# Attention stage: side work dealt out over the fills, rows of maxima issued by ScalarE, first load's q side waiting for q stores only

## The diff under test

- The row DMAs move from SyncE's queue to ScalarE's (`act_row`), behind the first exponential of the third head of each group; SyncE keeps stores and loads only, and the load of group 1 also waits for the row of group 2 of the batch before.
- The transpose of the maxima moves from behind the head into it, between its second and third fill.
- The stores count on one semaphore for each side: in the first load the query side waits for the six query stores, the key side for the six key stores.
- Side work of VectorE and ScalarE, which stood in blocks between heads, is dealt out one piece after a fill, and much of it stands up to one head (some two) later than before. `tiles`, `steps`, `fs`, `ns` and `k` in the helpers pick one piece of the old loops.

```diff
-        stored = signal("stored", 16 * N_STORES)
+        stored = [signal(f"stored{side}", 16 * N_STORES // 2) for side in range(2)]
...
-                if h % GROUP == 1 and not (last and h + GROUP > HEADS):
-
-                    g = h // GROUP
-                    if g:
-                        pe.wait_ge(*oe(i, g))
-                    else:
-                        pe.wait_ge(*(neg(i, N_SHIFT) if first else oe(i - 1, NG)))
-                    pe_turn_max(pe, *((i, g + 1) if g + 1 < NG else (i + 1, 0)))
+                    if f == 1 and h % GROUP == 1 and not (last and h + GROUP > HEADS):
+
+                        g = h // GROUP
+                        if g:
+                            pe.wait_ge(*oe(i, g))
+                        else:
+                            pe.wait_ge(*(neg(i, N_SHIFT) if first else oe(i - 1, NG)))
+                        pe_turn_max(pe, *((i, g + 1) if g + 1 < NG else (i + 1, 0)))
...
-                if h == 11 and not first:
+                if h == 12 and not first:
...
-                if h == 15 and norm:
-                    dve_max(dve, i + 1, h + AHEAD - HEADS, (0, 1))
-                    dve_hT_lo(dve, i + 2)
-                    dve_max(dve, i + 1, h + AHEAD - HEADS, (2,))
-                elif h + AHEAD < HEADS:
-                    dve_max(dve, i, h + AHEAD)
-                elif not last:
-                    dve_max(dve, i + 1, h + AHEAD - HEADS)
-                if h % GROUP == 1 and not (last and h + GROUP > HEADS):
-                    g = h // GROUP
-                    dve_neg_max(dve, *((i, g + 1) if g + 1 < NG else (i + 1, 0)))
-                if h in (0, 1) and not last:
-                    for n in range(2):
-                        dve_qk_rest(dve, i + 1, 2 * h + n)
-                if h == 4 and not first:
-                    dve_normal(dve, i - 1, 3, SIDE_B)
-                if h == 6 and not first:
-                    dve_o_lo(dve, i - 1)
-                if h == 7:
-                    dve_normal(dve, i, 0, SIDE_B)
-                if h == 10:
-                    dve_normal(dve, i, 1, SIDE_A)
-                    if not first:
+                for f in range(3):
+                    if h + AHEAD < HEADS:
+                        dve_max(dve, i, h + AHEAD, (f,))
+                    elif not last:
+                        dve_max(dve, i + 1, h + AHEAD - HEADS, (f,))
+                    if f == 2 and h % GROUP == 1 and not (last and h + GROUP > HEADS):
+                        g = h // GROUP
+                        dve_neg_max(dve, *((i, g + 1) if g + 1 < NG else (i + 1, 0)))
+                    if h == 1 and f < 2 and not last:
+                        dve_qk_rest(dve, i + 1, f)
+                    if h == 2 and f > 0 and not last:
+                        dve_qk_rest(dve, i + 1, 1 + f)
+                    if (h, f) == (5, 0) and not first:
+                        dve_normal(dve, i - 1, 3, SIDE_B)
+                    if h == 6 and f > 0 and not first:
+                        dve_o_lo(dve, i - 1, (f - 1,))
+                    if (h, f) == (8, 0):
+                        dve_normal(dve, i, 0, SIDE_B)
+                    if h == 8 and f > 0 and norm:
+                        dve_stats(dve, i + 2, (2 * f - 2, 2 * f - 1))
+                    if (h, f) == (9, 0) and norm:
+                        dve_moments(dve, i + 2)
+                    if (h, f) == (11, 0):
+                        dve_normal(dve, i, 1, SIDE_A)
+                    if (h, f) == (11, 1) and not first:
                         dve_add(dve, i - 1, 0)
-                if h == 11 and not first:
-                    dve_add(dve, i - 1, 1)
-                if h == 8 and norm:
-                    dve_stats(dve, i + 2)
-                if h == 12 and norm:
-                    dve_norm(dve, i + 2)
-                if h == 13:
-                    dve_normal(dve, i, 2, SIDE_A)
+                    if (h, f) == (13, 0) and not first:
+                        dve_add(dve, i - 1, 1)
+                    if h == 12 and f > 0 and norm:
+                        dve_norm(dve, i + 2, False, (2 * f - 2, 2 * f - 1))
+                    if (h, f) == (14, 0):
+                        dve_normal(dve, i, 2, SIDE_A)
+                    if h == 15 and f in (0, 2) and norm:
+                        dve_hT_lo(dve, i + 2, (f // 2,))
...
+        def act_exp(act, b, h, f, first):
+
+
+            if f == 0:
+                g = h // GROUP - (1 if h % GROUP == 0 else 0)
+                if g > 0:
+                    act.wait_ge(*pv(b, g))
+                elif not first:
+                    act.wait_ge(*pv(b - 1, NG + g))
+            w = (512, 512, 256)[f]
+            act.wait_ge(*stp(b, 3 * h + f + 1))
+            act.activation(probs[:, slot(h), 512 * f:512 * f + w], bank(f)[:, 0:w], ACT.Exp).then_inc(ex.sem, 1)
+
+        def act_row(act, b, g):
+            act.wait_ge(*neg(b, N_SHIFT * (g + 1)))
+            for j in range(N_SHIFT):
+                act.dma_start(q_stack[STACK + j:STACK + j + 1, GROUP * g:GROUP * (g + 1), :].rearrange(
+                    "a h (q p) -> a (h q) p", p=P), neg_top[:, j, :]).then_inc(row[g].sem, 16)
...
         def act_qk(act, b, n):
             act.wait_ge(*qp(b, n + 1))
-            if n == 0 and not (isinstance(b, int) and b == 0):
-                act.wait_ge(*stored(b - 1, stored.per))
+            if n % 2 == 0 and not (isinstance(b, int) and b == 0):
+                act.wait_ge(*stored[n // 2](b - 1, stored[0].per))
...
-                act_exp(act, i, h, first)
-                if h % GROUP == 0 and not (first and h == 0):
-                    act_keep_oT(act, *((i, h // GROUP - 1) if h else (i - 1, NG - 1)))
-                if h in (0, 1) and not last:
-                    for n in range(2):
-                        act_qk(act, i + 1, 2 * h + n)
-                    for n in range(2):
-                        act_qk2(act, i + 1, 2 * h + n)
-                if h == 3 and not last:
-                    act_values(act, i + 1)
-                if h == 6 and not first:
-                    act_o_hi(act, i - 1)
-                if h in (8, 9) and not first:
-                    act_delta(act, i - 1, h - 8)
-                if h == 14 and turn:
-                    act_hT(act, i + 2)
+                for f in range(3):
+                    act_exp(act, i, h, f, first)
+                    if f == 2 and h % GROUP == 0 and not (first and h == 0):
+                        act_keep_oT(act, *((i, h // GROUP - 1) if h else (i - 1, NG - 1)))
+                    if h == 1 and not last:
+                        if f < 2:
+                            act_qk(act, i + 1, f)
+                        else:
+                            act_qk2(act, i + 1, 0)
+                    if f == 0 and h % GROUP == 2 and not (last and h + GROUP > HEADS):
+                        g = h // GROUP
+                        act_row(act, *((i, g + 1) if g + 1 < NG else (i + 1, 0)))
+                    if h == 2 and f < 2 and not last:
+                        if f == 0:
+                            act_qk2(act, i + 1, 1)
+                        act_qk(act, i + 1, 2 + f)
+                    if h == 3 and f < 2 and not last:
+                        act_qk2(act, i + 1, 2 + f)
+                    if h == 4 and f < 2 and not last:
+                        act_values(act, i + 1, (f,))
+                    if h == 6 and f < 2 and not first:
+                        act_o_hi(act, i - 1, (f,))
+                    if h in (9, 10) and f == 0 and not first:
+                        act_delta(act, i - 1, h - 9)
+                    if turn:
+                        if (h, f) == (14, 1):
+                            act_hT(act, i + 2, 0)
+                        if (h, f) == (14, 2):
+                            act_hT_hi(act, i + 2, 0)
+                        if (h, f) == (15, 0):
+                            act_hT(act, i + 2, 1)
+                        if (h, f) == (15, 1):
+                            act_hT_hi(act, i + 2, 1)
...
-                                 qk_parts[side][:, j, m, :]).then_inc(stored.sem, 16)
+                                 qk_parts[side][:, j, m, :]).then_inc(stored[side].sem, 16)
 
         def sp_load(sp, b, g):
             if not (isinstance(b, int) and b == 0):
                 sp.wait_ge(*stp(b - 1, 3 * GROUP * (g + 1)))
-            if g == 0:
-                sp.wait_ge(*stored(b, stored.per))
+            if g == 1 and not (isinstance(b, int) and b == 0):
+                sp.wait_ge(*row[2](b - 1, row[2].per))
             for side, n, parts in LOADS:
+                if g == 0 and n[0] == 0:
+                    sp.wait_ge(*stored[side](b, stored[0].per))
                 src = parts_dram[side, parts, :, GROUP * g:GROUP * (g + 1), :]
                 if src.shape[0] == 1 and n[1] - n[0] > 1:
                     src = src.to_broadcast([n[1] - n[0], HD, GROUP, T])
```

(102 more changed lines are left out.)

## What the kernel has to compute

```python
qkv = (x @ w_qkv).reshape(Bx, Tx, 3, H, HD)          # 16 heads of 16 channels
scores = jnp.einsum('bhqd,bhkd->bhqk', q, k) * SCALE
scores = jnp.where(causal, scores, -jnp.inf)
geo_bias = q_proj[..., :, None] * k_proj[..., None, :]
scores = scores + head_scales[None, :, None, None] * geo_bias
attn = jax.nn.softmax(scores, axis=-1)
out = jnp.einsum('bhqk,bhkd->bhqd', attn, v)
return out.reshape(Bx, Tx, Cx) @ w_out
```

## Baseline

| what | value |
|---|---|
| median of 3 runs | 2698.3 us (2697.41 to 2700.79) |
| profiled execution: its own time, its span | 2689.7 us, 2687.9 us |
| PE busy, whole span | 2297.5 us (85%) |
| DVE, ACT, POOL busy, whole span | 1619.2, 1319.7, 483.9 us |
| attention, 1160 to 2160 us: PE, DVE, ACT, POOL busy | 871.40, 630.28, 541.03, 97.98 us of 1000 |
| the same stretch: granted TensorE clock, DMA share, GB/s | 0.96, 0.29, 72 |
| one batch in the middle, 1484 to 1547 us: PE, DVE, ACT busy | 55.06, 41.02, 34.60 us of 63 |

### Profiler output for the unedited kernel

The page is one execution under the profiler, slowest core; times in us unless marked ns, Lnnn a source line. Parts: engine busy times, 40 slices in busy tenths (PEclk is TensorE's granted clock), DMA queues, the critical chain, the costliest instruction groups (busy, mean ns, idle before and its releaser), DMA issues. The chain is left out here.

```text
span 2687.9 us, 45298 instructions
## 1 busy us (share of the span) xinstructions
PE 2297.5 (85%) x15010; PEld 1685.1 (63%) x15010; DVE 1619.2 (60%) x3537; ACT 1319.7 (49%) x2260; POOL 483.9 (18%) x397
## 2 busy tenths in 40 slices
PE   7999999999699997378888888888888875169997
PEld 6666666666588886245555555555555565158996
DVE  4667766765454443456666666666666655766664
ACT  3555565555455556235555555555555543034442
POOL 0011011100011116100000011111000022036664
PEclk8999999999799997679999999999999987579998
DMA  4200000000100000222322232233322228245542
GB/s 112 87 0 0 0 0 0 0 0 0 32 0 0 0 0 24 67 70 74 78 73 72 71 80 72 72 75 78 81 73 71 49 87 279 52 127 124 127 93 32
DMA packets 122975, 156.64 MB, mean 58 GB/s; under 512 B 26896, under 2 KB 104096, under 8 KB 122784
## 3 DMA queue, kind: packets, MB, share of 16 engines
q1 hardware_dynamic: 108576, 130.38, 17.7%
q0 software_dynamic: 14336, 25.44, 4.8%
HBM read 96.26 MB, written 58.98 MB: 58 GB/s over the span
## 5 line engine op out<-in xcount | busy, mean ns | idle before, releaser
L1483 DVE TENSOR_REDUCE at_top<-psum 128x1 f32<-128x512 f32 (+3 forms) x1024 | 446.7, 483 | 302.4 <-PE psum L1259 301.8
L1610 ACT ACTIVATE at_probs<-psum 128x512 f32<-128x512 f32 (+1 forms) x768 | 365.8, 530 | 347.8 <-PE psum L1277 345.5
L1257 PE MATMUL psum<-at_k_stack,at_q_stack 96*128 96x512 bf16 (+3 forms) x1024 | 296.1, 316 | 127.4 <-DMA at_k_stack<-qk_parts 71.9
L1275 PE MATMUL psum<-at_q_stack,at_k_stack 98*128 98x512 bf16 (+3 forms) x1024 | 289.9, 310 | 23.5 <-ACT at_probs L1610 16.8
L1257 PEld LDWEIGHTS psum<-at_k_stack,at_q_stack 96*128 96x128 bf16 x1024 | 103.3, 101 | 228.4 <-DVE at_top L1483 101.7
L1259 PE MATMUL psum<-at_mask_q,at_ident_b 128*128 128x128 bf16 x1024 | 206.9, 228 | 0.0
L1277 PE MATMUL psum<-at_mask_k,at_ident_b 128*128 128x128 bf16 x1024 | 202.9, 224 | 0.0
L1275 PEld LDWEIGHTS psum<-at_q_stack,at_k_stack 98*128 98x128 bf16 x1024 | 102.8, 100 | 116.3 <-issue 44.7
L1293 PE MATMUL psum<-at_probs,at_values 128*32 128x512 f32 (+3 forms) x2048 | 151.1, 436 | 0.9 <-ACT at_probs L1610 0.9
L2334 POOL DMA_INDIRECT out<-ex_result,slot_tokens x64 | 119.6, 1869 | 103.8 <-DVE ex_result L2466 89.2
L2512 ACT ACTIVATE ex_mid<-psum,ex_b_up 128x512 f32<-128x512 f32 x96 | 66.2, 690 | 106.2 <-PE psum L61 104.1
(11 more groups left out here) (401 smaller groups left out, 5896.5 us busy)
## 6 DMA issues: line engine op xcount, KB each, us to landing
qk_parts<-at_q_parts SPq DMA_DIRECT2D x96, 128.0 KB
qk_parts<-at_k_parts SPq DMA_DIRECT2D x96, 128.0 KB
at_q_stack<-qk_parts SPq DMA_DIRECT2D x64, 192.0 KB
at_k_stack<-qk_parts SPq DMA_DIRECT2D x64, 192.0 KB
x_residual<-in_x SPq DMA_DIRECT2D x16, 512.0 KB, 3.8
at_q_stack<-qk_parts SPq DMA_DIRECT2D x64, 128.0 KB
at_k_stack<-qk_parts SPq DMA_DIRECT2D x64, 128.0 KB
token_rows<-ro_h_tok SPq DMA_DIRECT2D x16, 512.0 KB, 3.0
```

The source lines that it names most:

```text
L1257: pe.matmul(out, q_stack[0:STACK, h, qt * P:(qt + 1) * P], k_stack[0:STACK, h, 0:w], start=True, stop=True)
L1275: pe.matmul(bank(bk)[:, col:col + w], k_stack[0:STACK + N_SHIFT, h, kt * P:(kt + 1) * P], q_stack[0:STACK + N_SHIFT, h, kt * P:T], start=T ...
L1483: dve.tensor_reduce(top[:, h, qt:qt + 1], bank(MAX0 + n % 2)[:, col:col + w], AX.X, ALU.max).then_inc(mxr.sem, 1)
L1610: act.activation(probs[:, slot(h), 512 * f:512 * f + w], bank(f)[:, 0:w], ACT.Exp).then_inc(ex.sem, 1)
```

## Timing with the edit

About level: a run takes 0.49% less time than it did.

| | before | after |
|---|---|---|
| median | 2697.31 us (2691.75 to 2700.79, 6 runs) | 2683.04 us (2679.31 to 2690.3, 6 runs) |
| profiled execution: own time, span | 2689.7, 2687.9 us | 2682.69, 2680.9 us |
| row of group 1 of one batch in the middle to that of the next | 63.12 us | 62.21 us |

The ratio is 0.9951, with a 95% interval from 0.9936 to 0.9966: faster by half a per cent, 14 us, where 38 were forecast. The profiled executions lie only 7 us apart, as the one before was a little faster than its six runs, so the trace shows about half of what the times do.

The account below looks back on a forecast made before the run. Attention was taken as bound by TensorE, busy 55 of 63 us a batch. Gains of 40, 12 and 25 us against prices of 30 and 8 (-77 + 38 = -39 us) gave 2659 us, range 2600 to 2722.

Parts of the forecast that it names:

- the load wait: TensorE's wait for the loaded stacks: an earlier first load takes three quarters of 15 x 3.6 us, 40 us gained.
- VectorE's side work: Side work dealt out by fills between TensorE's pieces: halves TensorE's 50.9 us wait for the maxima, 25 us gained.
- a price on ScalarE: ScalarE issues 64 rows at 1.20 us, 77 us while TensorE's next scores wait; 40% shows, 30 us lost.
- later query and key parts: Parts made later may hold TensorE's key and value products 0.5 us a batch, 8 us lost.
- the slow clock behind the wait: Matmuls after the load wait take 0.53 us instead of 0.33; losing this gains 0.8 us a batch, 12 us.
- The rival that ScalarE issues the row too late: Follow-up theory on group 2's row: issued behind ScalarE's exponential, so TensorE waits some 1.5 us before head 8; no chance given.
- The other way that the prediction named: Later stores keep the load wait, ScalarE's issue shows in full: +77 against 25 us, about 2750 us; slower given 0.27.

## Looking back

### Why the prediction was right in its direction and wrong in its size

The forecast was 2659 us, 38 to 39 us faster than before, and 14 were measured. It set gains at the load wait and at VectorE's side work against a price on ScalarE and one for later query and key parts.

**The load wait: right mechanism, sized too small.** The prediction read that the first load stood behind a row in SyncE's queue, counted on three quarters of 3.6 us of waiting in each of 15 batches, 40 us, and 12 us for the slow clock behind the wait. The wait went whole: 71.9 us in 16 pieces before, 15.5 us in one piece after. Head 9, where it stood (heads are numbered from 0 to 15), shrank from 8.47 to 3.14 us, 5.33 us a batch: the 3.6 us of the wait and, as the rest, some 1.8 us behind it (an estimate), where 0.8 had been put. In the kernel before with only the query side of this load put ahead of the row, the batch went from 63.69 to 58.38 us and the time to 0.9667 of that of before (interval 0.9644 to 0.9689), some 90 us; with the whole load ahead it went to 0.9701, some 80 us. So this part by itself is worth 80 to 90 us, and 15 times 5.33 us is 80 in the changed kernel too, where the prediction gave it 52.

**The failed step, and the main cause: the prediction had no term for what the early load does to the row of maxima that is issued while it is under way.** It priced the later query and key parts as a wait of TensorE of 0.5 us a batch, 8 us in all, and counted their later stores only for the start of the load, 2 to 4 us earlier than before; 3.8 us were measured, so that much was right. The row was taken to land as it did, a term put at nothing without a reason. The runs show 3.24 us a batch there, 49 us in 15 batches. The dealt-out parts are finished later, so the last key store was issued 24.5 us after the start of a batch (median) instead of 19.95.

The early load is therefore issued from 24.7 to 29.7 us, and the row of maxima of group 2 at 29.2, while the load's packets run. In one batch in the middle its two DMAs land 4.1 and 6.0 us after their issue, where they took 1.7 us before; in the last 2 us of that time the 16 DMA engines are busy to a share of only 0.10, so that what the row waits for there is read as the load's tail on a few engines. Head 8 waits for the row, 1.48 us in the same batch, and in 8 of 14 batches it also runs at a granted clock of 0.68 to 0.76 on the mean, in the other 6 at 1.00. Heads 7 and 8 together grew from 8.85 to 12.09 us a batch; with the dealt-out work alone, in the old order, they took 8.76. That is the largest part of what the load had gained, and that the load causes it was shown from both sides.

In the changed kernel with the key side of the load held until the row had landed, the row's two DMAs landed after 2.3 and 4.1 us in one batch, these two heads took 9.88 us and the time was 2656.21 us, ratio 0.9869 (0.9850 to 0.9887). And with the same queue order, SyncE issuing both the load and the row behind it, these two heads took 9.23 us with the old side work and 14.23 us with the dealt-out one; the times were 0.9701 and 1.000 of that of before. That the late stores come from the query and key parts alone, and not from another piece of the dealt-out work, is read from the order of the pieces; it was not run by itself.

**The rival that ScalarE issues the row too late falls.** With SyncE issuing it, behind the load, the wait for the rows was 54.4 us instead of 27.4. And with ScalarE issuing it, but the whole first load held until the row had landed, the row landed after 1.7 to 1.8 us and heads 7 and 8 took 9.48 us; that kernel took 1.0202 of the time of before, as the load was then so late that head 9 took 9.09 us.

**VectorE's side work: half of the wait for the maxima was to go, 25 us.** It fell from 50.9 to 36.4 us, 14.5, but others came: the key product now waits for the remainders, 10.2 us instead of 1.7. With the dealt-out work alone, rows and loads in the order of before, the kernel took 1.0040 of the time of before (1.0026 to 1.0055). Outside the head with the load wait its batch took 55.40 us against 55.22 before, though its wait for the maxima fell from 50.9 to 32.6 us: other time took the place of that wait, and the gain of this term did not come.

**ScalarE's price for issuing the rows: 30 us of 77 were to show, which is near.** With SyncE issuing them, heads 0 to 3 took 20.14 instead of 21.18 us and heads 10 to 15 took 17.18 instead of 17.78, together 1.64 us in each of 15 batches, 25 us. Most of what goes in heads 0 to 3 sits in head 3, whose scores wait for an exponential that stands behind two DMA issues of 1.15 us together.

Counted by heads, against the kernel before: 5.33 us gained at the load, 3.24 given back at the row, 1.61 in heads 0 to 3 (1.04 of them go when SyncE issues the rows), 0.13 elsewhere. 0.35 us of a batch are left in the trace; the times, 14 us over 15 batches, say 0.9.

That the direction came out right is in part luck. Of 77 us that were to be gained, 25 at VectorE did not come, and the load gave 80 instead of 52; by the heads the losses were 75 us, where 38 had been put. The other way that the prediction named, the load wait staying as it was, did not come either: that wait went.

### What to carry to other kernels

When a bulk transfer is moved earlier, look up which small transfer on the critical path is issued while it is under way, and when that one is due: here the row landed 2.5 us before it was due, and the early load takes all of that even when it starts to go out 7 us ahead of the row, where 0.4 us of waiting is left in a batch. With only the query side of the load that far ahead, no wait is left. And look at when the last packets of the transfer are through, not at the mean share of the DMA engines: the row still waited at a share of 0.10. Side work that feeds a transfer is not free to slide by a head: price it also by where its transfer then lies. And try the parts of a bundled change one by one: here the early load alone takes 3.0 to 3.3% off, and the bundle takes 0.5%.

### What the runs showed of the hardware

A queue of its own did not spare the row. ScalarE's row DMAs ran on their own queue (the page of the kernel after lists it as below), and in one batch the two that were issued into the load landed after 4.1 and 6.0 us; in SyncE's queue, behind the same load, after 3.6 and 6.5 us. Over fourteen batches the median of the second DMA is 5.95 and 6.28 us.

```profile
q1 hardware_dynamic: 104480, 129.85, 17.7%
q0 software_dynamic: 14336, 25.44, 5.0%
q10 hardware_dynamic: 4096, 0.53, 0.1%
```

The Trainium skill, "DMA: Bandwidth & Descriptors", section "Rules for kernel authors", says that DMAs spread over the issuing engines all run on the same 16 DMA engines and that spreading saves only issue time; the landings above agree.

The granted clock followed the short waits in some batches only. PE's columns (us, busy and instructions, granted clock, DMA share, GB/s) for the stretch behind the row's wait, in two batches after; ahead of them stands the first score product of head 8 in the first of these batches, from PE's timeline:

```profile
1448.25 0.61 PE L1275 MATMUL psum<-at_q_stack,at_k_stack 98*128 98x512 bf16 x1 [1.16 <-DMA at_q_stack<-at_neg_top]
```

```profile
1448.30:1454.70 6.40, 6.40 (x49) 0.61 0.50 92
1512.86:1518.30 5.44, 5.44 (x55) 1.00 0.49 88
```

The first stretch follows a wait of 1.16 us and ran mostly at the lower level of 1.2 GHz; the second follows one of 1.48 us and ran at 2.4 GHz. So the length of this wait does not by itself decide the clock, and head 8 took from 5.41 to 7.79 us in different batches.
